# Early first-layer weights, four FFN result banks with paired roots, and two banks for the last turns

## What was changed

The first layer's projection weights are loaded near the start into free columns of the tile `u`, and ScalarE copies them into their place in `w` behind the last convolution; the load behind it fetches the other three layers. The wait for that load moves from the start of attention to the second layer's first projection on TensorE, and to the first use of the value bias on VectorE. `back_bank` gives bank 6 to the second half of the last two turns. FFN results use banks 2 to 5. VectorE takes the moments of two chunks, one root for both, and then applies both; the last two chunks stay single.

```diff
-        swg, swu, swd = carve(u[:, 9 * N + BT * (H + 2) + H:], [P] * 3)
+        swg, swu, swd, first_w = carve(u[:, 9 * N + BT * (H + 2) + H:], [P] * 3 + [3 * H])
...
-        def back_bank(n):
-            return bank[7][:, :]
+        def back_bank(n, hf):
+            return bank[6 if hf and n >= B + STEPS - 2 else 7][:, :]
...
+            sp.dma_start(first_w.rearrange("p (l m f) -> p l m f", l=1, m=3), a["wqkv"][:, 0:1]).then_inc(first_in, 16)
...
             sp.wait_ge(c2_ps, 2 * B)
-            sp.dma_start(wqkv, a["wqkv"]).then_inc(attn_in, 16)
+            sp.dma_start(wqkv[:, 1:], a["wqkv"][:, 1:]).then_inc(attn_in, 16)
...
             def key_values(n):
+                if n == 0:
+                    dve.wait_ge(attn_in, 32)
...
-            dve.wait_ge(attn_in, 32)
             dve.wait_ge(te_out, 16 * PARTS)
             attention(0, EXPERTS_AT)
...
-            for j in range(XCHUNKS):
-                if j < XCHUNKS - 1:
-                    add_routed(j)
-                if j == XCHUNKS - 2:
-                    add_routed(j + 1)
+            def ffn_stats(j, at):
                 dve.wait_ge(f2_ps, j + 1)
-                tile = lambda t: bank[2 + j % 2][:, t * H:(t + 1) * H]
-                rstd = z[:, 0:CT]
-                moments(CT, tile, EPS_LN, rstd)
                 for t in range(CT):
-                    ins = dve.scalar_tensor_tensor(ft[j % 2][:, t, :], tile(t), mv[:, t, 0:1], ln2g_b[:, :],
-                                                   ALU.subtract, ALU.mult)
+                    dve.bn_stats(stats[:, at + t, :], bank[2 + j % 4][:, t * H:(t + 1) * H])
+
+            def ffn_norm(j, at):
+                for t in range(CT):
+                    ins = dve.scalar_tensor_tensor(ft[j % 2][:, t, :], bank[2 + j % 4][:, t * H:(t + 1) * H],
+                                                   mv[:, at + t, 0:1], ln2g_b[:, :], ALU.subtract, ALU.mult)
                 ins.then_inc(f2_read, 1)
                 dve.drain()
                 for t in range(CT):
                     dst = x_tm[:, j * CT + t, :]
-                    ins = dve.scalar_tensor_tensor(dst, ft[j % 2][:, t, :], rstd[:, t:t + 1], dst, ALU.mult, ALU.add)
+                    ins = dve.scalar_tensor_tensor(dst, ft[j % 2][:, t, :], rstd2[:, at + t:at + t + 1], dst, ALU.mult, ALU.add)
                 ins.then_inc(sum_ready, 1)
+            for j in range(0, XCHUNKS - 2, 2):
+                add_routed(j)
+                ffn_stats(j, 0)
+                add_routed(j + 1)
+                ffn_stats(j + 1, CT)
+                scale_of(2 * CT, EPS_LN, rstd2)
+                ffn_norm(j, 0)
+                ffn_norm(j + 1, CT)
+            for j in range(XCHUNKS - 2, XCHUNKS):
+                add_routed(j)
+                ffn_stats(j, 0)
+                scale_of(CT, EPS_LN, rstd2)
+                ffn_norm(j, 0)
...
+            act.wait_ge(first_in, 16)
+            act.activation(wqkv_r[:, 0:3 * H], first_w, ACT.Copy).then_inc(first_ready, 1)
...
                 for hf in halves:
-                    if n or hf:
+                    if n == B + STEPS - 2 and hf:
+                        pe.wait_ge(out_read, 2 * STEPS)
+                    elif n > B + STEPS - 2:
+                        pe.wait_ge(back_done, 2 * n + hf - 1)
+                    elif n or hf:
                         pe.wait_ge(back_done, 2 * n + hf)
...
+                    if k == 0 and n == 0:
+                        pe.wait_ge(first_ready, 1)
+                    if k == 0 and n == B:
+                        pe.wait_ge(attn_in, 32)
...
-                if j >= 2:
-                    pe.wait_ge(f2_read, j - 1)
+                if j >= 4:
+                    pe.wait_ge(f2_read, j - 3)
                 for t in range(CT):
-                    o, tok = bank[2 + b][:, t * P:(t + 1) * P], slice(t * P, (t + 1) * P)
+                    o, tok = bank[2 + j % 4][:, t * P:(t + 1) * P], slice(t * P, (t + 1) * P)
...
-            pe.wait_ge(attn_in, 32)
             attention(0, EXPERTS_AT)
```

More of the change, by code:

```diff
@@ L214, in block_kernel @@
         attn_in = sem("attn_in")
+        first_in = sem("first_in")
+        first_ready = sem("first_ready")
         tables_in = sem("tables_in")
@@ L909, in add_routed @@
                 dve.tensor_tensor(dst, dst, routed[:, j * CT:(j + 1) * CT, :], ALU.add)
-            dve.wait_ge(ln2_in, 16)
-            for j in range(XCHUNKS):
-                if j < XCHUNKS - 1:
-                    add_routed(j)
-                if j == XCHUNKS - 2:
-                    add_routed(j + 1)
+            def ffn_stats(j, at):
                 dve.wait_ge(f2_ps, j + 1)
-                tile = lambda t: bank[2 + j % 2][:, t * H:(t + 1) * H]
-                rstd = z[:, 0:CT]
-                moments(CT, tile, EPS_LN, rstd)
                 for t in range(CT):
-                    ins = dve.scalar_tensor_tensor(ft[j % 2][:, t, :], tile(t), mv[:, t, 0:1], ln2g_b[:, :],
-                                                   ALU.subtract, ALU.mult)
+                    dve.bn_stats(stats[:, at + t, :], bank[2 + j % 4][:, t * H:(t + 1) * H])
[3 more added lines that the diff above has]
+                                                   mv[:, at + t, 0:1], ln2g_b[:, :], ALU.subtract, ALU.mult)
                 ins.then_inc(f2_read, 1)
@@ L927, in _ @@
                     dst = x_tm[:, j * CT + t, :]
-                    ins = dve.scalar_tensor_tensor(dst, ft[j % 2][:, t, :], rstd[:, t:t + 1], dst, ALU.mult, ALU.add)
+                    ins = dve.scalar_tensor_tensor(dst, ft[j % 2][:, t, :], rstd2[:, at + t:at + t + 1], dst, ALU.mult, ALU.add)
                 ins.then_inc(sum_ready, 1)
+            dve.wait_ge(ln2_in, 16)
+            for j in range(0, XCHUNKS - 2, 2):
[11 more added lines that the diff above has]
+                ffn_norm(j, 0)
         @block.scalar
@@ L954, in feature_major @@
                     act.wait_ge(back_ps, 2 * n + hf + 1)
-                    dst, src = h_fm[:, s:s + HALF], back_bank(n)
+                    dst, src = h_fm[:, s:s + HALF], back_bank(n, hf)
                     if n < B:
@@ L1111, in _ @@
             act.wait_ge(te_out, 16 * PARTS)
+            act.wait_ge(first_ready, 1)
             for r in range(2):
@@ L1194, in back @@
                 for hf in halves:
-                    if n or hf:
+                    if n == B + STEPS - 2 and hf:
[3 more added lines that the diff above has]
+                    elif n or hf:
                         pe.wait_ge(back_done, 2 * n + hf)
                     for t in range(CT):
-                        ins = pe.transpose(back_bank(n)[:, t * P:(t + 1) * P], xh[:, hf * CT + t, :], ident)
+                        ins = pe.transpose(back_bank(n, hf)[:, t * P:(t + 1) * P], xh[:, hf * CT + t, :], ident)
                     ins.then_inc(back_ps, 1)
```

## The computation

```python
xn = layernorm(x)
x = x + attn(xn) + moe(xn)

def attn(x):                                   # B, N, H = 4, 1024, 128
    h = conv1d_grouped(x, conv1, 5 taps); h = gelu(h); h = conv1d_grouped(h, conv2, 5 taps)
    h = layernorm(h + x) * ln0_g + ln0_b
    for i in range(4):                         # four layers of linear attention, 16 heads
        q = gelu(h @ Wq[i] + bq[i]) + 0.21; k = gelu(h @ Wk[i] + bk[i]) + 0.21; v = h @ Wv[i] + bv[i]
        z = 1 / (q . mean(k) + 1e-6); kv = rope(k).T @ v / N
        h = layernorm(rope(q) @ kv * z + h) * lnA_g[i] + lnA_b[i]
    f = gelu(h @ W1 + b1) @ W2 + b2            # 128 -> 512 -> 128
    return layernorm(f + h) * ln2_g + ln2_b

def moe(x):                                    # 64 experts, 6 of them for each token, and a shared expert
    routed = sum of the 6 chosen experts' down(silu(gate x) * (up x)), weighted
    return shared(x) + routed
```

## Baseline

| what | value |
|---|---|
| median of three runs | 723.21 us (723.12 to 727.6) |
| profiled execution, its own time | 722.0 us |
| profiled execution, span | 720.2 us |
| TensorE matmul busy | 643.7 us, 89% |
| TensorE weight load busy | 514.9 us, 71% |
| VectorE busy | 508.4 us, 71% |
| ScalarE busy | 370.2 us, 51% |
| GpSimd busy | 496.2 us, 69% |
| mean granted TensorE clock | 0.972 |

### Its profile

One profiled execution on the slowest core, in us unless ns is written; L12 is line 12 of the kernel. 1 busy time (PEld: TensorE's weight loads), 2 busy tenths in 40 slices (PEclk: granted clock), 3 DMA queues, 4 the chain that ended last, 5 costly groups with the idle time before them and its releaser, 6 DMA issues.

```text
span 720.2 us, 15706 instructions
## 1 busy us (share of the span) xinstructions
PE 643.7 (89%) x4568; PEld 514.9 (71%) x4569; DVE 508.4 (71%) x1790; ACT 370.2 (51%) x765; POOL 496.2 (69%) x417
## 2 busy tenths in 40 slices
PE   0799878949999699999999999699999999998993
PEld 0743443327777599999999999577777777765773
DVE  5999579853787566666676666277878787855677
ACT  1654355434555365555555554265666555677340
POOL 1140677776777777774178888888878888888870
PEclk9999999978999899999999999899999999999997
DMA  9999999497111378888689997332322323233431
GB/s 310 189 134 411 171 356 368 164 371 276 49 49 48 112 235 266 266 269 259 212 266 245 256 248 190 49 38 34 38 45 41 38 34 37 34 38 49 67 63 44
DMA packets 71768, 114.68 MB, mean 159 GB/s; under 512 B 10658, under 2 KB 42660, under 8 KB 68772
## 3 DMA queue, kind: packets, MB, share of 16 engines
q1 hardware_dynamic: 41508, 88.76, 40.4%
q0 software_dynamic: 30208, 25.29, 18.9%
HBM read 55.02 MB, written 58.98 MB: 158 GB/s over the span
## 4 chain that ended last, share of the span: by engine, by line
PE 78%; DVE 10%; ACT 6%; issue 2%; DMA 2%; DVEq 1%; SPq 0%; ACTq 0%
PE bank L1490 10%; PE bank L1471 10%; PE bank L1330 8%; PE bank L1315 6%; PE bank L1463 5%; PE bank L1384 4%; PE bank L1168 4%; PE bank L1385 4%; PE bank L1394 4%; PE bank L1226 3%; PE bank L1406 3%; PE bank L1479 2%; PE bank L1198 2%; PE bank L1370 2%; PE bank L1188 2%
## 5 line engine op out<-in xcount | busy, mean ns | idle before, releaser
L504 POOL DMA_INDIRECT xn_r<-rows_out,addr x192 | 284.8, 1484 | 79.9 <-issue 58.2
L490 POOL DMA_INDIRECT rows_in<-xn_r,addr x192 | 193.3, 1007 | 57.9 <-issue 51.2
L1471 PE MATMUL bank<-arena,u 128*128 x640 | 84.6, 275 | 0.3 <-ACT u L1125 0.3
L1490 PE MATMUL bank<-arena,u 128*128 x640 | 84.6, 276 | 0.0
L1471 PEld LDWEIGHTS bank<-arena,u 128*128 128x128 f32 x640 | 77.8, 192 | 0.6 <-issue 0.6
L1490 PEld LDWEIGHTS bank<-arena,u 128*128 128x128 f32 x640 | 77.8, 192 | 0.3 <-issue 0.2
L1125 ACT ACTIVATE u<-bank 128x512 f32<-128x512 f32 x80 | 47.6, 597 | 58.9 <-PE bank L1463 58.8
L870 DVE TENSOR_TENSOR u<-u,bank 128x256 f32<-128x256 f32 x80 | 33.7, 421 | 58.3 <-ACT u L1133 57.5
L1330 PE MATMUL bank<-u 128*128 128x130 f32 x512 | 65.8, 291 | 8.6 <-DVE u L795 8.6
L1330 PEld LDWEIGHTS bank<-u 128*128 128x128 f32 x512 | 64.2, 206 | 9.1 <-DVE u L795 9.1
L943 ACT ACTIVATE u<-u,nmr,rstd_r 128x128 f32<-128x128 f32 x160 | 63.5, 482 | 1.8 <-DVEq L760 1.6
(11 more groups left out here) (179 smaller groups left out, 1224.0 us busy)
## 6 DMA issues: line engine op xcount, KB each, us to landing
rows_in<-arena SPq DMA_DIRECT2D x20, 1032.0 KB, 22.6
u<-rows_in SPq DMA_DIRECT2D x80, 258.0 KB
rows_out<-u SPq DMA_DIRECT2D x80, 256.0 KB
arena<-in_wgu SPq DMA_DIRECT2D x1, 4096.0 KB
arena<-in_wed SPq DMA_DIRECT2D x1, 4096.0 KB
arena<-x_pairs SPq DMA_DIRECT2D x16, 255.5 KB, 11.8
rows_in<-xn_r,addr POOLq DMA_INDIRECT x192, 6.2
xn_r<-rows_out,addr POOLq DMA_INDIRECT x192, 3.2
```

Of the source, the lines that this page charges most:

```text
L490: pool.indirect_dma_start(xs[p][:, :], bass.IndirectOffsetOnAxis(addr[:, q:q + 1].bitcast(U32), 0), xn_w[:, t, :], None).then_inc(scattere ...
L504: pool.indirect_dma_start(routed[:, t, :], None, ys[p][:, :], bass.IndirectOffsetOnAxis(addr[:, q:q + 1].bitcast(U32), 0), compute_op=ALU. ...
L1471: ins = pe.matmul(bank[2 + b][:, t * P:(t + 1) * P], xT[b][:, t * P:(t + 1) * P], wgu_sb[:, bass.ds(expert(r, t), 1), :].rearrange("p a v ...
L1490: ins = pe.matmul(bank[6 + b][:, t * P:(t + 1) * P], hT[b][:, t * P:(t + 1) * P], wed_sb[:, bass.ds(expert(r, t), 1), :].rearrange("p a v ...
```

## Measured

The edit hardly moved the run time (-0.44%).

| what | before | changed |
|---|---|---|
| median, 18 runs each | 723.25 us (718.92 to 727.6) | 719.65 us (716.75 to 724.34) |
| ratio to before | | 0.9956, 95% interval 0.9935 to 0.9977 |
| profiled execution, its own time | 722.0 us | 722.0 us |
| profiled execution, span | 720.2 us | 720.2 us |
| TensorE matmul busy | 643.7 us | 642.2 us |

The account below looks back on a forecast made before the run. The prediction took a chain across engines as the bound, with VectorE setting the end: about 7.0 us of TensorE lead less 2.7 us given back leaves 4.3 us, from 723.2 to 718.9 us, range 716.2 to 721.5.

Parts of the forecast that it names:

- Start of attention: At the first layer's query product on VectorE (line 782): it starts at about 153.8 instead of 157.61, 3.8 us sooner, not 4.8.
- Clock before the key sums: TensorE idles longer before the key sums, so its clock is low there as before; no gain or loss booked.
- The rival that I named: At the key sums: shorter idle time lets them run at full clock, about 3 us more; over 1% faster, chance 0.10.
- Last turns: At the last two turns on TensorE: two banks remove a 1.62 us wait in each, 3.2 us in all.
- Shared roots: At the last norms on VectorE: chunk 4's gain-and-sum pair and aggregation fall behind chunk 5's arrival, giving back 2.7 us.
- The sum: Whole kernel: of TensorE's 7.0 us lead, 2.7 us are given back, so 4.3 us remain.
- The end belongs to VectorE: Last norms: VectorE sets the end from chunk 5's result, ready at 696.04 before and about 689.0 with the change, to 717.49.
- the indirect gathers: Before the last routed sums: waiting for them might lose the early lead; slower by over 1%, chance 0.04.
- The 0.5 us net: At the end of the kernel: 3.2 us gained by two banks in the last turns, less 2.7 us given back by pairing.

## Looking back

### Why the prediction was right, and what it left out

The main cause of the 0.44% is the early load of the first layer's weights. With it alone the kernel took 719.11 us, ratio 0.9949 (0.9930 to 0.9968), where the whole change has 0.9956. The other two parts together bring nothing that can be measured: two banks for the last turns alone gave a ratio of 0.9987 (0.9963 to 1.0011), four FFN banks with shared roots alone 1.0053 (1.0032 to 1.0074). Together they largely cancel: in the trace TensorE reaches FFN chunk 5 (of 0 to 7) 3.68 us sooner, and from there to the end it takes 2.57 us longer.

Point by point:

- Start of attention: I expected VectorE's query product 3.8 us sooner and not 4.8, since VectorE is still busy with the convolution's last norm. It came 3.5 us sooner: 10.42 us after ScalarE's last copy of a convolution result out of its bank instead of 13.91. The memset and the two key-mean operations between the norm and the product took 1.32 us and not 1.2, and the norm ended 0.16 us later after that copy. In all five traces with the early weights the figure is 10.41 to 10.46 us; in the three without it is 13.3, 13.9 and 16.8 us. So the part also takes a variable DMA wait out of the kernel.
- Clock before the key sums: I expected it low as before and booked nothing, and that held. TensorE waits 7.67 us instead of 4.34, and the 32 matmuls begin at a granted clock of 0.50, the lower of its two levels (1.2 GHz), in both: 6.58 us before, 6.19 us changed, 3.74 us for the same work later in the kernel at 2.4 GHz. That a TensorE left idle falls to 1.2 GHz is what the Trainium skill states in "TensorE: Matmul & The Clock Gate", Part 1: The HAM clock gate; these rows agree. The rival that I named, key sums at full clock after a shorter idle time, has a condition that the change does not bring: this idle time becomes longer, as I had written a few lines above it.
- Last turns: I took the 1.62 us of idle time twice, 3.2 us. TensorE gained 3.68 us from the first FFN matmul to chunk 5 (54.75 us instead of 58.43), 1.84 us a turn: from its first half to the matmul behind it a turn took 2.71 us before and 0.87 us changed. The idle time shown counts from the end of the first half's row (0.60 us long), and matmuls that need not wait start before that: the matmul at 656.07 begins 0.17 us before the end of the row in front of it (655.58 + 0.66).
- Shared roots: I expected 2.7 us to be given back behind chunk 5. It was 2.57 us in the changed kernel (26.73 us to the end instead of 24.16) and 2.6 us with the shared roots and four banks alone (26.7 us).
- The sum was 4.3 us; measured are 3.2 us by the ratio and 3.6 us by the medians, inside the range. The interval of the ratio, 1.7 to 4.7 us, holds the 4.3 us too.

The step that failed in part is the one that gave the end to VectorE and TensorE alone: "The end belongs to VectorE: from 696.04, when chunk 5's result is ready". In the changed kernel's first trace it holds, as VectorE waits for no gather there. It fails in what it implies, that the two turns' lead would reach the end if the roots were not shared. With the roots single again and all else of the change kept, the kernel took 719.11 us (ratio 0.9959), level with the change, and VectorE waited 5.94 us for the gathers of chunks 4 and 5. With the second bank for the last turns as the only change it waited 2.40 us for them, and the gain was 0.9 us by the ratio, clear of 3.6 us.

I named the indirect gathers only as a way for a lead to be lost and did not price them. They are a third chain of almost fixed length: from GpSimd's first gather to the issue of its last 341.5 us in the kernel before (356.73 to 698.23), and 340.5 to 342.3 us in the seven other traces. Its start moves with the expert stage, 197.5 to 199.5 us behind the first query product in all eight traces, so the early weights move it; nothing in the last norms does. In the trace of the kernel before it left 1.5 us: three kernels in which VectorE waited for the gathers of chunks 4 and 5 end 20.4 to 20.5 us after the last gather is issued, and the kernel before ends 22.0 us after it. This room is that of one execution. With the early weights alone, and so with the last stage unchanged, VectorE waited 1.33 us for the gathers, in an execution where TensorE had lost 1.7 us less to a low clock behind the expert stage (granted clock from 450 to 470 us 0.92 instead of 0.83).

With single roots, and the routed sums of two chunks moved behind their gains so that the moments need no gather, the kernel took 717.66 us (ratio 0.9926) and waited for no gather. That is below the 719.11 us with early sums, but the intervals overlap, and in its trace it ended no earlier than the gathers would have let the early sums end. What the wait for the gathers costs in the median is therefore open.

So the forecast rests on the 3.8 us at the start, which the runs bear out. The 0.5 us net that it counted at the end is too small for the timings to show; the two traces have 1.1 us there (3.68 less 2.57). How the difference of about 1 us to the measured gain divides between chance at the clock (in the changed kernel's trace 1.3 us went before the last stage, with a stretch at a granted clock of 0.83) and the gathers is not settled: single runs of either kernel spread over 7 to 9 us.

### What to carry to other kernels

Where a last stage joins several chains, find for each the time from its last instruction to the end, not only the one that the chain of waits names: in the trace before, the gathers were 1.5 us behind, and of the 3.6 us that two banks took off TensorE 0.9 us arrived (at most 2.7 by the interval). Look at more than one execution, as a low clock on one engine moves the chains against each other. A sum that needs late data can go behind the work that doesn't need it, and that took the waits away here; the gain beside early sums, 2.4 us by the ratios, is not clear of the noise. Sharing a fixed cost between two chunks delays the first until the second has come. In the middle of the stage that was free here, as VectorE still waited 5.9 and 7.5 us for TensorE before the second chunk of a pair; at the end it cost 2.6 us.

### What the runs showed of the hardware

GpSimd's indirect gathers that only write go out every 1.25 us, and those that add to what is there mostly every 1.84 us, with nothing between them but 0.30 us each. In the kernel before the pace changes at the first adding one:

```profile
374.25 0.94 POOL L504 DMA_INDIRECT xn_r<-rows_out,addr  x1 [0.30 <-issue]
375.50 0.94 POOL L504 DMA_INDIRECT xn_r<-rows_out,addr  x1 [0.30 <-issue]
376.75 1.58 POOL L504 DMA_INDIRECT xn_r<-rows_out,addr  x1 [0.30 <-issue]
378.63 1.55 POOL L504 DMA_INDIRECT xn_r<-rows_out,addr  x1 [0.30 <-issue]
```

The pace changes with the adding and not with the time in the kernel: at 527.25, where the second half of the tokens begins with its writing gathers, an instruction takes 0.98 us again.

From the end of the last adding instruction of a group to VectorE's start behind it are 1.7 to 2.0 us in three kernels in which VectorE waited: 687.76 - 686.06 with the early weights alone, 684.72 - 682.90 with single roots, 688.21 - 686.18 with the second bank alone. From its start they are 3.2 to 3.6 us. The Trainium skill, "DMA: Bandwidth & Descriptors", Anatomy of one DMA, gives a fixed cost of about 2.0 us for a DMA on GpSimd's path, setup and completion together. The part behind the instruction is near that figure; counted from the instruction's start, these gathers of 64 KB take more.

TensorE's clock behind the expert stage falls to its lower level in all eight traces, after 4.26 us of idle time in each, but for different lengths: the granted clock from 450 to 470 us is 0.92 in the mean in two of them and 0.83 in the other six.
